# Dense products between the solve's stages, another order on all engines, and one preloaded table set

**Profiler page.** One profiled execution on the slowest core, in us unless ns is written; L12 is line 12 of the kernel. 1 busy time (PEld: TensorE's weight loads), 2 busy tenths in 40 slices (PEclk: granted clock), 3 DMA queues, 4 the chain that ended last, 5 costly groups with the idle time before them and its releaser, 6 DMA issues.

```text
span 3661.3 us, 223305 instructions
## 1 busy us (share of the span) xinstructions
PE 3105.6 (85%) x104704; PEld 2721.0 (74%) x104704; DVE 2666.7 (73%) x5507; ACT 1786.1 (49%) x3071; POOL 1282.8 (35%) x1219
## 2 busy tenths in 40 slices
PE   6888888888888888888888888888888888888885
PEld 5777777777777777777777777777777777777774
DVE  4777777777777777777777777777777777777775
ACT  3455455454554544545545545455445455454452
POOL 3333333333333333333333332333333333333332
PEclk9999999999999999999999999999999999999997
DMA  3000000000000000000000000000000000000000
GB/s 105 15 15 21 15 18 19 15 21 18 15 20 20 15 18 16 21 18 16 21 18 16 18 18 18 18 16 21 18 15 21 19 15 21 14 20 18 15 15 17
DMA packets 39536, 73.05 MB, mean 20 GB/s; under 512 B 9812, under 2 KB 10836, under 8 KB 38616
## 3 DMA queue, kind: packets, MB, share of 16 engines
q1 hardware_dynamic: 38616, 58.77, 5.8%
HBM read 41.97 MB, written 16.78 MB: 16 GB/s over the span
## 4 chain that ended last, share of the span: by engine, by line
PE 63%; ACT 19%; issue 13%; DVE 3%; SPq 1%; DMA 0%; POOL 0%; POOLq 0%; ACTq 0%; DVEq 0%
PE bank L1022 15%; ACT L492 9%; PE bank L1209 7%; PE bank_a L1146 5%; PE bank_b L1126 4%; PE bank_a L1126 3%; PE bank_a L1173 3%; PE bank L1029 3%; ACT yc L492 3%; PE bank_b L1199 3%; PE bank_b L1173 2%; PE bank_a L1162 2%; PE bank_a L1154 2%; PE bank_a L1199 2%; PE bank L1065 2%
## 5 line engine op out<-in xcount | busy, mean ns | idle before, releaser
L492 ACT ACT_TABLE_LOAD x511 | 655.6, 1283 | 21.3 <-DVE shift L722 12.1
L383 POOL TENSOR_TENSOR w_ffn_int<-state,plast 128x256 f32<-128x256 f32 x128 | 94.4, 738 | 575.1 <-DVE plast L795 455.5
L492 ACT ACTIVATE pw<-bank_a 128x512 f32<-128x512 f32 x192 | 113.3, 590 | 327.0 <-PE bank_a L1146 326.5
L1146 PE MATMUL bank_a<-pw,w_ffn_int 32*32 32x64 f32 x16384 | 259.6, 216 | 5.5 <-DVE pw L705 4.2
L1209 PE MATMUL bank<-w_o,yc 128*128 128x512 f32 x512 | 255.9, 624 | 9.3 <-DVE yc L705 9.3
L1022 PE MATMUL bank<-xm_rg,w_r 128*128 128x128 f32 x2048 | 258.6, 281 | 0.6 <-issue 0.5
L1022 PE MATMUL bank<-xm_v,w_v 128*128 128x128 f32 x2048 | 255.8, 278 | 0.0
L1146 PEld LDWEIGHTS bank_a<-pw,w_ffn_int 32*32 32x32 f32 x16384 | 237.8, 106 | 22.2 <-DVE pw L705 4.6
L1022 PEld LDWEIGHTS bank<-xm_rg,w_r 128*128 128x128 f32 x2048 | 248.1, 198 | 1.6 <-issue 1.6
L1146 PE MATMUL bank_a<-first,w_ffn_int 32*32 32x64 f32 x8192 | 142.7, 218 | 123.5 <-issue 123.5
L1022 PE MATMUL bank<-xm_k,w_k 128*128 128x128 f32 x2048 | 242.0, 277 | 3.6 <-issue 3.6
(11 more groups left out here) (197 smaller groups left out, 8172.2 us busy)
## 6 DMA issues: line engine op xcount, KB each, us to landing
xin<-in_x SPq DMA_DIRECT2D x128, 128.0 KB, 2.6
xres<-in_x SPq DMA_DIRECT2D x128, 128.0 KB, 2.8
out<-o_sb SPq DMA_DIRECT2D x128, 128.0 KB, 2.4
w_ffn_int<-in_weight_q SPq DMA_DIRECT2D x1, 2048.0 KB, 9.3
w_k<-in_Wk SPq DMA_DIRECT2D x1, 1024.0 KB
w_r<-in_Wr SPq DMA_DIRECT2D x1, 1024.0 KB
w_v<-in_Wv SPq DMA_DIRECT2D x1, 1024.0 KB
w_o<-in_Wo SPq DMA_DIRECT2D x1, 1024.0 KB, 13.1
```

Source lines behind the costliest of these rows:

```text
L383: return nc.gpsimd.tensor_tensor(out_, in0, in1, ALU.mult)
L492: return nc.scalar.activation(out_, in_, func, **kw)
L1146: ins = mm(bank_a[q, 64 * n:64 * n + 64], pt[q, g, :], source[q, g, 0:2].rearrange("p j t -> p (j t)"), start=True, stop=True)
```

**Timings so far.**

- median of 2 runs: 3673.44 us (3665.65 to 3681.22)
- the profiled execution: 3663.71 us, span 3661.3 us
- TensorE matmul, weight load: 3105.6 us (85%), 2721.0 us (74%)
- VectorE, ScalarE, GpSimd: 2666.7 us (73%), 1786.1 us (49%), 1282.8 us (35%)
- mean granted TensorE clock: 0.953

**Task.**

```python
xm = x[None] + xx[None] * (lo + time_maa)          # xx: the token before minus this one
r, k, v = xrg @ Wr.T, xk @ Wk.T, xv @ Wv.T
g = tanh(xrg @ gate_w1.T) @ gate_w2                # decay w and gates a, ma, mk in the same way
kk = k + tanh(xk @ kkk_w1.T) @ kkk_w2              # then each head's kk is divided by its length
def step(s, inp):                                  # one token: s is 32 x 32 for each head
    sa = einsum('bhij,bhj->bhi', s, a_)
    s = s * w_ + sa * b_ + v_ * k_
    return s, einsum('bhij,bhj->bhi', s, q_)
y = heads_normalised(y) * ln_w + ln_b + bonus      # bonus: (sum of r * k * faaaa) * v
x = x + y * g @ Wo.T
x = x + quantised(layernorm(x)) @ weight_q.T * scales + bias
```

**Modification.** Each engine's calls within a tile step are put in another order. On TensorE `keys` takes its output blocks in two calls, and `values`, `queries` and `project_out` are cut into more calls that stand between the solve's stages. ScalarE gets a call `exp_tables`, which loads the table set that holds ln and exp, ahead of `log_sigmoid`; `mk_gate` and `normalised` stand ahead of it, and `log_variance` and `inverse_deviation` directly after the first gates. GpSimd's `kept_keys` gets a wait for `a_a`. On VectorE `token_major_keys` comes first and `bonus` stands ahead of `undecayed`. The diff (8 leading blanks cut):

```diff
@@ -396 @@
 
     def kept_keys(i):
         pool.wait_ge(v_k, count(i, 1, 0))
+        pool.wait_ge(a_a, count(i, 1, 1))
         pool.wait_ge(a_ma, count(i, 1, 1))
         mul(kept[:], ga[:], gma[:]).then_inc(g_keep, 1)
 
@@ -446 @@
 
     def tile_step(i, mix=True, project=True, solve=True, finish=True):
         j, m, n = i + 1, i - 1, i - 2
-        if solve:
+        if mix:
+            norm_rstd(j)
+        if solve:
+            decayed_state(m, 0)
             bonus(m)
             weighted_bonus(m)
-        if mix:
-            norm_rstd(j)
         if project:
             kept_keys(i)
-        if solve:
-            decayed_state(m, 0)
         if finish:
             add_bonus(n)
+            norm2_rstd(n)
+        if project:
+            undecayed(i)
+        if solve:
+            decayed_state(m, 1)
+        if finish:
+            residual_bias(n)
         if solve:
             bonus_values(m)
-        if project:
-            undecayed(i)
-        if finish:
-            norm2_rstd(n)
-            residual_bias(n)
-        if solve:
-            decayed_state(m, 1)
         if mix:
             mixed_inputs(j, XWA, XRG)
         if finish:
@@ -608 @@
         act.wait_ge(v_ysqT, count(n, 1, 0))
         run(ysq[:], y_sb[:], ACT.Square).then_inc(a_ysq, 1)
 
+    def exp_tables():
+        nc.scalar.preload_act_table_set("natural_log_exp_and_others")
+
     def log_variance(n):
         act.wait_ge(v_yvar, count(n, 1, 1))
         run(gn_var[:], gn_var[:], ACT.Ln, scale=1.0 / HS, bias=gn_eps[:]).then_inc(a_lnv, 1)
@@ -636 @@
             keys(i)
             a_gate(i)
             ma_gate(i)
-            squares(i)
-        if solve:
-            power(m, 0)
         if finish:
             log_variance(n)
             inverse_deviation(n)
+        if solve:
+            power(m, 0)
+        if project:
+            squares(i)
+        if finish:
+            head_affine(n)
+        if solve:
+            power(m, 1)
         if project:
             decay_gate(i)
-        if solve:
-            power(m, 1)
-        if project:
+            mk_gate(i)
+        if mix:
+            normalised(j)
+        if project:
+            exp_tables()
             log_sigmoid(i)
-        if finish:
-            head_affine(n)
-        if project:
-            mk_gate(i)
+        if mix:
+            front_transposed(j)
+        if project:
+            log_squares(i)
+        if solve:
+            power(m, 2)
+        if project:
+            exponentials(i)
             values(i)
-        if mix:
-            normalised(j)
-        if project:
-            log_squares(i)
-        if solve:
-            power(m, 2)
-        if mix:
-            front_transposed(j)
-        if project:
-            exponentials(i)
+            key_decay(i)
             queries(i)
         if mix:
             low_rank(j)
-        if project:
-            key_decay(i)
-        if solve:
+        if solve:
+            solution(m, 0)
             output_gate(m)
-            solution(m, 0)
         if project:
             gate_hidden(i)
+        if finish:
+            quantised(n)
         if solve:
             solution(m, 1)
             outputs(m, 0)
-        if finish:
-            quantised(n)
         if mix:
             hidden(j, 0)
+            hidden(j, 1)
         if solve:
             outputs(m, 1)
-        if mix:
-            hidden(j, 1)
 
     act.wait_ge(const_done, 1)
     tile_step(-1, project=False, solve=False, finish=False)
@@ -927 @@
 
     def tile_step(i, mix=True, project=True, solve=True, finish=True):
         j, m, n = i + 1, i - 1, i - 2
+        if solve:
+            token_major_keys(m)
         if mix:
             norm_input(j)
+        if finish:
+            head_variance(n)
         if solve:
             scores_b(m)
+            token_major_values(m)
         if project:
             removal_keys(i)
-        if solve:
-            token_major_values(m)
+        if mix:
+            norm_shift(j)
+        if solve:
+            enter(m)
+        if finish:
+            head_norm(n)
+        if solve:
+            power(m, 0)
+        if project:
+            key_norm(i)
+        if solve:
             bonus_rows(m)
-        if finish:
-            head_variance(n)
-        if solve:
-            power(m, 0)
-        if project:
-            key_norm(i)
-        if mix:
-            norm_shift(j)
-        if finish:
-            head_norm(n)
-        if project:
-            decay_sums(i)
-        if solve:
-            enter(m)
             power(m, 1)
             scores_k(m)
         if finish:
             gate_heads(n)
         if project:
+            decay_sums(i)
             key_decay(i)
         if solve:
+            power(m, 2)
+        if mix:
+            shift_mix(j)
+        if project:
+            removal_directions(i)
+        if solve:
+            right_hand_sides(m, 0)
+            half_inverse(m)
+        if finish:
+            residual(n)
+        if solve:
             bonus_sums(m)
-            token_major_keys(m)
-            power(m, 2)
-        if mix:
-            shift_mix(j)
-        if solve:
-            half_inverse(m)
-        if project:
-            removal_directions(i)
-        if solve:
-            right_hand_sides(m, 0)
             inverse(m)
         if finish:
-            residual(n)
-        if solve:
-            bonus(m)
+            quantiser(n)
+        if solve:
             update_state(m, 0)
         if finish:
-            quantiser(n)
             quantised_rows(n)
         if mix:
             mixed_inputs(j, XWA, XWA)
@@ -984 @@
         if mix:
             mixed_inputs(j, XK, XV)
             mixed_inputs(j, XRG, XRG)
+        if solve:
+            bonus(m)
         if project:
             undecayed(i)
             decayed(i)
@@ -1072 @@
         pe.wait_ge(v_xm, count(i, 4, n + 2))
         full(fb[(3, 2)[n]], w, x, [0]).then_inc(p_hid, 1)
 
-    def keys(i):
-        pe.wait_ge(g_xm, count(i, 4, XK + 1))
-        pe.wait_ge(v_xm, count(i, 4, XRG + 1))
-        full(fb[0], w_k, xm[XK], range(KB)).then_inc(p_k, 1)
+    def keys(i, blocks):
+        if blocks[0] == 0:
+            pe.wait_ge(g_xm, count(i, 4, XK + 1))
+            pe.wait_ge(v_xm, count(i, 4, XRG + 1))
+        ins = full(fb[0], w_k, xm[XK], blocks)
+        if blocks[-1] == KB - 1:
+            ins.then_inc(p_k, 1)
 
     def gates(i):
         pe.wait_ge(a_hid, count(i, 2, 2))
@@ -1228 @@
     def tile_step(i, mix=True, project=True, solve=True, finish=True):
         j, m, n = i + 1, i - 1, i - 2
         if project:
-            keys(i)
+            keys(i, [0, 1])
+            keys(i, [2, 3])
         if solve:
             scores_b(m)
         if project:
             gates(i)
         if solve:
             scores_k(m)
+        if project:
+            queries(i, [0])
+            decay_gate(i)
+        if solve:
             power(m, 0)
         if project:
-            decay_gate(i)
-            queries(i, [0, 1])
             values(i, [0])
+            values(i, [1])
         if solve:
             power(m, 1)
         if project:
-            values(i, [1, 2, 3])
-            queries(i, [2, 3])
+            queries(i, [1])
+            values(i, [2])
+            queries(i, [2])
         if solve:
             power(m, 2)
         if mix:
             transposed_input(j)
         if finish:
-            project_out(n, [0, 1])
+            project_out(n, [0])
         if solve:
             from_values(m, 0)
+            from_state(m, 0)
+        if project:
+            values(i, [3])
+        if finish:
+            project_out(n, [1])
+        if solve:
             half_inverse(m)
         if finish:
-            project_out(n, [2, 3])
+            project_out(n, [2])
+            project_out(n, [3])
+        if solve:
+            inverse(m)
+        if project:
+            queries(i, [3])
         if mix:
             low_rank(j)
         if solve:
-            from_state(m, 0)
-            inverse(m)
+            solve_step(m, 0)
             output_gate(m)
-            solve_step(m, 0)
             from_solutions(m, 0)
         if project:
             gate_hidden(i)
@@ -1276 @@
             quantised(n)
         if solve:
             solve_step(m, 1)
+        if finish:
+            feed_forward(n)
         if mix:
             hidden(j, 0)
+            hidden(j, 1)
         if solve:
             from_solutions(m, 1)
-        if finish:
-            feed_forward(n)
-        if mix:
-            hidden(j, 1)
 
     pe.wait_ge(const_done, 1)
     pe.wait_ge(mix_loaded, MIX_LOADED)
```

More of the change, by code:

```diff
@@ L649, in tile_step @@
                 if project:
-                    log_sigmoid(i)
-                if finish:
-                    head_affine(n)
-                if project:
+                    decay_gate(i)
                     mk_gate(i)
-                    values(i)
                 if mix:
                     normalised(j)
+                if project:
```

(12 more changed lines are left out.)

6 lines of the change are left out of this document (2 added, 4 removed).

**Estimate beforehand.** TensorE was taken to be bound by instruction blocks of 128 products, at least some 3.75 us apart. -4.4 + 0.3 + 0.4 = -3.7 us for each of 63 periods, -233 us, gave 3431, as a median 3440 us; range 3290 to 3590.

**Outcome.** The kernel now needs 7.7% less time.

The changed kernel takes 3388.42 us (median of 9 runs, 3379.21 to 3398.02) against 3670.52 us (8 runs) of the kernel before: ratio 0.923, 95% interval 0.9211 to 0.925. Forecast were 3440 us and a range of 3290 to 3590. The profiled execution took 3398.02 us.

A forecast was written before the change was run, and what follows sets the result against it.

The forecast's parts named there:

- Instruction blocks as the bound: TensorE's instructions arrive in blocks of 128 products; a block starts no sooner than some 3.75 us after the last.
- The 3.75 us: Estimated least time between block starts on TensorE, from restarts 3.89 and 3.68 us apart.
- The main term: TensorE's new order puts dense products among small ones; time lacking in blocks falls from 10.1 to 5.7 us a tile.
- Data waits, +0.4: TensorE's waits for data: no gain taken, 0.4 us a tile added as fewer stops hide them; ends -0.5 and +3.
- The margins: Slack in a hand-walked tile before TensorE needs data: power 0 1.3 us, power 2 1.2, old state 1.7.
- Changes of kind, +0.3: TensorE switches between small and dense products 28 times a tile, not 22, at 0.05 us: 0.3 us more.
- Tables at nothing: ScalarE's table loads fall by 128 to 383, 164 us of ScalarE, costed at nothing since TensorE seldom waits for ScalarE.
- "cost nothing" for the other engines' orders: GpSimd's and SyncE's new orders and waits hold up nothing due: cost nothing, bounds 0 and +1.
- VectorE didn't become the bound: Rival: VectorE, with 41.7 us of work a tile, becomes the bound and the gain is small, say 3630 us; chance 0.14.
- the stops didn't go almost entirely: Rival: TensorE's stops go almost entirely, 48.7 us a period, 3229 us; chance 0.08, below 3290.
- GpSimd's order kept its margin: Rival: GpSimd's norm2_rstd, with 1.7 us margin, holds the state back; slower, 3740 us; chance 0.06.
- the preload did stand in for the two loads: Rival: on ScalarE automatic ln and exp loads stay behind the preload, 7 a tile, not 6; 3445 us; chance 0.05.

The follow-up runs named there:

- power 0 back: Changed kernel with power 0 right behind scores_k, queries' first block and decay_gate behind it instead of ahead: ratio 0.9378 to the kernel before.
- the blocks alone: A kernel of its own, TensorE alone running small and dense products on constant data: 3.73 us per block of 128 small products, 1.99 of it work.
- stream 5: In a kernel of TensorE products alone: 80 small and 48 dense per block, cut into 8 turns of 10 small and 6 dense; 9.6 us a block.
- ScalarE old: Changed kernel with ScalarE's order of before (511 table loads, values behind the exponentials), VectorE and GpSimd new: ratio 1.0915 to the kernel before.
- stream 2: In a kernel of TensorE products alone: 112 small and 16 dense products per block; 3.68 us a block with no stop.
- the kernel of streams: A kernel of its own, rest of the reference left out, input copied to output, TensorE running five mixes of products: 3.73 us per 128 small products.
- stream 4: In a kernel of TensorE products alone: 80 small and 48 dense products per block, not finely cut; 6.8 us a block.

**Why the prediction was right, and where it wasn't.**

- *Instruction blocks as the bound.* Right, shown directly: 127.3 products between stops, 3.73 us a block with no other engine at work, and stops that end when a packet of instructions has come. (The 3.75 us were called the middle of 3.89 and 3.68; that is 3.79.)
- *The main term, -4.4 us a tile.* Right in kind, shown by power 0 back and by the blocks alone; in size only together with other things. By the labels of the profile issue waits fell by 2.2 us a tile (6.0 to 3.7), half of the term; data waits fell by 1.6. The rest of the 4.2 is in products that ran faster while the granted clock of the stretch between first and last keys rose from 0.96 to 0.99 (windows view, before and then after: from, to and length, busy time, clock, share of DMA, GB/s). The prediction's reading, that the lacking time of a block holds all three since a wait or a slow product takes the place of a stop, would give 45.6 + 5.7 = 51.3 us against 51.42. No run separates it from luck, that is from a stop term too large and a data term of the wrong sign that offset each other.

```profile
28.80:3532.91 3504.11, 3012.00 (x101622) 0.96 0.07 18
```
```profile
28.79:3268.46 3239.67, 2978.93 (x101621) 0.99 0.07 19
```

- *Data waits, +0.4.* Wrong sign: -1.6. In the kernel before they were 164 us in all, 2.6 a tile, where the prediction says some 140 and 2.2; 24 of them stand in the first tile. Two of them make nearly the whole gain: that for xn went from 76.8 to 14.5 us, the last in one piece at the start, where up to 0.5 us a tile were kept; and that for u_sb (37.1 us) is gone, as said. The sum set new waits against it. The margins were walked well: s_old was ready 1.7 us ahead of its products, as said (1767.71 against 1769.44), and the new waits are there, but on the weight loads, which run beside the matmuls: 0.9 us a tile ahead of the inverse for 0.7 said, and 0.36 ahead of the powers for 0.2 to 0.5 said.

```profile
PEld bank_a L1169 <- DVE w_ffn_int L843: 57.4, 64, 1.6
...
PEld bank_a L1153 <- DVE pw L707: 22.8, 61, 2.4
```

The matmuls themselves wait 1.5 us in the whole run for the first and 4.2 for the second, which the kernel before had too. The step took a load's wait for a wait of TensorE.

- *Changes of kind, +0.3.* Not seen as a term of its own. The Trainium skill's "TensorEngine Tiling (Array Packing)", "Key Properties", says that a change of tiling mode drains the engine. No run shows a drain as such; in long stretches a change costs 0.06 us at most, in the finely cut stream 5 it costs 0.17.
- *Tables at nothing.* The count of 383 was right, and beside the old TensorE order fewer loads and the other engines' new orders gain nothing (1.001). What 128 more loads would cost beside the new orders was not tried by itself; the run with ScalarE old (1.0915) has them together with the old order. But "cost nothing" for the other engines' orders hid what they are worth: without them the new TensorE order is 3.8% slower than before. The step priced the new orders only as a set, and asked of none what it would cost to lack it.
- *The size.* 3.7 us a period forecast, 4.2 measured; 3440 against 3388 us. The term furthest off is the data waits, forecast at +0.4 and measured at -1.6; the main term, counted in stops, is off by as much the other way.
- *The rivals.* VectorE didn't become the bound (79% busy); the stops didn't go almost entirely, 239 of 383 us are left; GpSimd's order kept its margin; the preload did stand in for the two loads.

**What to carry to other kernels.**

Before giving "issue" waits of TensorE to overhead, count the products between two of them: distances that are multiples of one number (here 127 or 128) point to instruction supply. Then dense products placed among small ones can fill the block's time, at best for nothing (stream 2), in the kernel before at half their cost, since other stops grew. Reorder all in-order engines together: check each moved call against every wait queued in front of its consumer, since a good order of one engine beside the old order of another can be worse than either kernel. Here 128 table loads fewer bought nothing while TensorE's order was the old one: ask first which engine waits for what stands behind a load. And read a wait on the matmuls, not on the weight loads alone, before adding it to a sum.

**What the runs showed of the hardware beyond that.**

While DMA copies the input in the kernel of streams, a block of 128 small products takes far longer, here from 10.91 to 17.93 and to 26.05 us. The last two lines are windows: from, to and length, TensorE's busy time, granted clock, share of DMA, GB/s; one beside the copy, one behind it:

```profile
10.91 3.63 PE L37 MATMUL bank<-v,w 32*32 32x64 f32 x128 [4.28 <-issue]
17.93 3.63 PE L37 MATMUL bank<-v,w 32*32 32x64 f32 x128 [3.39 <-issue]
26.05 3.63 PE L37 MATMUL bank<-v,w 32*32 32x64 f32 x128 [4.48 <-issue]
```
```profile
10.00:30.00 20.00, 10.89 (x384) 10.28 (x384) 0.00 (x0) 0.51 0.97 316
70.00:100.00 30.00, 15.93 (x1028) 14.70 (x1030) 0.00 (x0) 1.00 0.02 4
```

7.0 and 8.1 us a block in place of 3.73; the products themselves take 3.63 us there in place of 1.99, with the granted clock at the lower of its levels (0.51 in this stretch, 1.2 GHz for nearly all of it) behind stops of 3 to 4 us. The packets of instructions take 0.9 to 1.3 us each in this stretch as well, but they start 6.4 to 9.5 us apart, where behind the copy it is 3.4 to 4.3. So the instructions come late; that the traffic is what delays them is likely but was not varied.

Cutting finely costs: stream 5 has the products of stream 4 in turns of 10 small and 6 dense, and a turn takes 521.59 - 520.39 = 1.20 us, though 10 x 0.015 + 6 x 0.116 are 0.85. That is 0.35 us a turn, 0.17 for each change of kind, where the prediction read 0.06 between blocks of 8 and 128.

```profile
520.39 0.41 PE L37 MATMUL bank<-v,w 32*32 32x64 f32 x10
520.73 0.94 PE L43 MATMUL bank<-v,w 128*128 128x128 f32 x6
521.59 0.41 PE L37 MATMUL bank<-v,w 32*32 32x64 f32 x10
```
